# Four emptied pipes a unit on TensorE in the second edge loop

## The edit

Each of TensorE's four groups in a unit of the second loop (the radials of three tiles, the radials of two tiles, the edge sums, the turned sums) now ends with a `drain`, and the drain gives the group's signal. Before, one drain stood behind both groups of radials, and the last matmul of the edge sums and of the turned sums gave the signal. The radials' one semaphore becomes two, one for x and one for y. VectorE waits for each half's signal before the products of that half, and ScalarE waits for the second half's. The matmuls, their order and their data stay as they are.

```diff
--- before.py
+++ after.py
@@ -763,7 +763,7 @@
         hidden_ready, hot_ready, rho_ready = sem("hidden_ready"), sem("l1_hot_ready"), sem("rho_ready")
         window_ready, apart_ready = sem("l1_window_ready"), sem("apart_ready")
         dots_ready, turns_ready, inputs_ready = sem("dots_ready"), sem("turns_ready"), sem("inputs_ready")
-        radials_ready = sem("radials_ready")
+        radial_ready = [sem("radial_x_ready"), sem("radial_y_ready")]
         prods_ready = [sem("prods_x_ready"), sem("prods_y_ready")]
         along_ready, full_ready, summed, red_ready = sem("along_ready"), sem("full_ready"), sem("l1_summed"), sem("red_ready")
         turned, added = sem("l1_turned"), sem("l1_added")
@@ -841,7 +841,7 @@
                         h = 0 if u < DIST[0][1] else 1
                         act.wait_ge(dist_landed[h], (g + 1) * 16)
 
-                        act.wait_ge(radials_ready, freed(g, u))
+                        act.wait_ge(radial_ready[1], freed(g, u))
                         act.activation(hidden[s][0:HID, :].rearrange("h (j p) -> h j p", p=P), dist[u].rearrange("h (p j) -> h j p", j=G), ACT.Relu, bias=b1c[HID * h:HID * (h + 1), 0:1],
                                        scale=w1c[HID * h:HID * (h + 1), 0:1]
                                        ).then_inc(hidden_ready, 1)
@@ -866,7 +866,8 @@
         @block.tensor
         def _(pe):
             pe.wait_ge(w_ready, 1)
-            pe.sem_inc(radials_ready, CREDIT)
+            for h in range(2):
+                pe.sem_inc(radial_ready[h], CREDIT)
             passes = load_passes(pe, keep)
 
             def radials(g, u):
@@ -877,7 +878,7 @@
                     pe.wait_ge(prods_ready[h], g * U + (u + CREDIT))
                     for j in range(tiles):
                         pe.matmul(radial[h][:, j, 0:R], hidden[s][:, (j0 + j) * P:(j0 + j + 1) * P], w2p[:, :], start=True, stop=True)
-                pe.drain().then_inc(radials_ready, 1)
+                    pe.drain().then_inc(radial_ready[h], 1)
 
             def sum_edges(g, u):
                 s = SLOT[u]
@@ -886,18 +887,18 @@
                 pe.wait_ge(added, freed(g, u))
                 for j in range(G):
                     for k in range(2):
-                        last = pe.matmul(sums_ps[s][k * WINDOW:(k + 1) * WINDOW, 0:HALF], hot[s][:, j, :],
-                                         prods[s][:, j, MUL + 16 * k:MUL + 16 * (k + 1), :].rearrange("e o i -> e (o i)"),
-                                         start=(j == 0), stop=(j == G - 1))
-                last.then_inc(summed, 1)
+                        pe.matmul(sums_ps[s][k * WINDOW:(k + 1) * WINDOW, 0:HALF], hot[s][:, j, :],
+                                  prods[s][:, j, MUL + 16 * k:MUL + 16 * (k + 1), :].rearrange("e o i -> e (o i)"),
+                                  start=(j == 0), stop=(j == G - 1))
+                pe.drain().then_inc(summed, 1)
 
             def turn(g, u):
                 s = SLOT[u]
                 pe.wait_ge(red_ready, done(g, u))
                 for k in range(2):
-                    last = pe.matmul(sums_ps[s][k * 32:(k + 1) * 32, TURN:TURN + WINDOW], red[s][:, :], ident[:, k * WINDOW:(k + 1) * WINDOW],
-                                     start=True, stop=True)
-                last.then_inc(turned, 1)
+                    pe.matmul(sums_ps[s][k * 32:(k + 1) * 32, TURN:TURN + WINDOW], red[s][:, :], ident[:, k * WINDOW:(k + 1) * WINDOW],
+                              start=True, stop=True)
+                pe.drain().then_inc(turned, 1)
 
             with pe.Fori(0, passes) as p:
                 radials(p * B, 0)
@@ -985,7 +986,7 @@
                 if h == 0:
                     dve.wait_ge(inputs_ready, done(g, u))
                     dve.wait_ge(summed, freed(g, u))
-                    dve.wait_ge(radials_ready, done(g, u) + CREDIT)
+                dve.wait_ge(radial_ready[h], done(g, u) + CREDIT)
                 comp = rows[u][:, j0:j0 + tiles, :].rearrange("e t (k w) -> e t k w", w=16)
                 ra = radial[h][:, :, 0:RA].rearrange("e t (o i) -> e t o i", i=16)
                 dve.tensor_tensor(prods[s][:, j0:j0 + tiles, 0:16, 0:16], ra, comp[:, :, 0:1, :].to_broadcast([P, tiles, 16, 16]), ALU.mult)
```

## The computation

```python
edge_index = jnp.stack([src, dst])
x = _layernorm(x + _L0_gnn_ref(x, edge_attr_2, L0_gnn_weight, L0_gnn_root_w, L0_gnn_root_b, edge_index), axis=-1)
x = _layernorm(x + _L1_gnn_ref(x, edge_weight, edge_attr_3, edge_index, ...), axis=-1)

def _L1_gnn_ref(features, abs_distances, rel_vec, edge_index, w1, b1, w2, b2):
    src, dst = (edge_index[0], edge_index[1])
    R = jax.nn.relu(abs_distances[:, None] @ w1 + b1) @ w2 + b2      # 64 hidden, 384 radials of an edge
    Y = spherical_harmonics(rel_vec)
    Fj = features[src]
    ...
            Rb = R[:, r_off:r_off + sz].reshape(E, mo, mi, n_lf)
            Fb = Fj[:, _F_OFFS[j]:_F_OFFS[j + 1]].reshape(E, mi, 2 * li + 1)
            for k, lf in enumerate(range(abs(lo - li), lo + li + 1)):
                C = _W3J[lo, lf, li]
                Yf = Y[:, lf * lf:(lf + 1) * (lf + 1)]
                acc = acc + _NORM[i] * jnp.einsum('euv,ef,evi,ofi->euo', Rb[..., k], Yf, Fb, C)
    ...
    out = jnp.zeros((features.shape[0], msg.shape[1]), dtype=features.dtype)
    out = out.at[dst].add(msg)
    return out
```

## The kernel as it stood

| | |
|---|---|
| time, median of three runs | 8068.08 us (8067.74 to 8072.55) |
| the profiled execution | 8068.83 us, span 8067.0 us |
| TensorE matmuls, busy in the whole span | 6619.3 us (82%) |
| VectorE busy in the whole span | 5837.2 us (72%) |
| GpSimd busy in the whole span | 5941.5 us (74%) |
| ScalarE busy in the whole span | 2788.2 us (35%) |
| units of the second loop | 625 |

### Profiler output for the unedited kernel

The page is one execution under the profiler, slowest core; times in us unless marked ns, Lnnn a source line. Parts: engine busy times, 40 slices in busy tenths (PEclk is TensorE's granted clock), DMA queues, the critical chain, the costliest instruction groups (busy, mean ns, idle before and its releaser), DMA issues. The chain is left out here.

```text
span 8067.0 us, 123958 instructions
## 1 busy us (share of the span) xinstructions
PE 6619.3 (82%) x30415; PEld 3561.9 (44%) x30415; DVE 5837.2 (72%) x14821; ACT 2788.2 (35%) x7061; POOL 5941.5 (74%) x6257
## 2 busy tenths in 40 slices
PE   7666677667666666666699999999999999999998
PEld 3333333333333333333355555555555555555555
DVE  5444444444444444444599999999999999999999
ACT  1111111111111111111355555555555555555554
POOL 7777777777777777777577777777777777777774
PEclk9888888888888888888799999999999999999999
DMA  2111111111111111111233233323333333233332
GB/s 34 16 16 16 16 16 16 16 16 16 16 16 16 16 16 16 16 16 16 53 65 64 63 64 64 64 63 63 65 64 63 63 65 64 63 63 65 65 63 54
DMA packets 640188, 331.75 MB, mean 41 GB/s; under 512 B 522097, under 2 KB 572412, under 8 KB 639918
## 3 DMA queue, kind: packets, MB, share of 16 engines
q0 software_dynamic: 200000, 205.20, 14.7%
q10 hardware_dynamic: 266000, 112.04, 6.9%
q1 hardware_dynamic: 174168, 14.29, 1.7%
HBM read 324.65 MB, written 6.40 MB: 41 GB/s over the span
## 5 line engine op out<-in xcount | busy, mean ns | idle before, releaser
L575 PE MATMUL sums_all<-spread,hot 128*64 128x289 f32 x6250 | 2201.4, 513 | 1193.2 <-issue 645.1
L453 DVE TENSOR_TENSOR spread<-own_ps,rows 128x1440 f32<-128x1440 f32 x625 | 1036.1, 1658 | 1732.9 <-DMA rows<-in_x,idx_b 999.1
L164 POOL DMA_INDIRECT rows<-table_dram,idx_a x1875 | 1791.8, 956 | 669.9 <-issue 668.4
L164 POOL DMA_INDIRECT rows<-in_x,idx_a x1875 | 1769.9, 944 | 582.9 <-issue 570.5
L575 PEld LDWEIGHTS sums_all<-spread,hot 128*64 128x64 f32 x6250 | 1001.1, 169 | 2090.9 <-issue 1726.2
L889 PE MATMUL sums_ps<-prods,hot 128*64 128x272 f32 x12500 | 1570.3, 396 | 180.4 <-issue 140.3
L164 POOL DMA_INDIRECT rows<-table_dram,idx_b x1250 | 1199.4, 960 | 422.5 <-issue 421.2
L164 POOL DMA_INDIRECT rows<-in_x,idx_b x1250 | 1179.7, 944 | 380.9 <-issue 379.7
L879 PE MATMUL radial_x<-w2p,hidden 128*128 128x384 f32 x3750 | 1380.3, 504 | 36.7 <-ACT hidden L845 34.2
L889 PEld LDWEIGHTS sums_ps<-prods,hot 128*64 128x64 f32 x12500 | 951.1, 136 | 882.9 <-DVE acc L1026 229.4
L667 ACT ACTIVATE flat<-sums_all 64x289 f32<-64x289 f32 x625 | 254.5, 407 | 2882.4 <-PE sums_all L575 2879.6
(11 more groups left out here) (148 smaller groups left out, 4637.7 us busy)
## 6 DMA issues: line engine op xcount, KB each, us to landing
dist_ab<-in_edge_weight ACTq DMA_DIRECT2D x125, 480.0 KB
dist_ab<-in_edge_weight ACTq DMA_DIRECT2D x125, 320.0 KB
rows<-in_x,idx_a POOLq DMA_INDIRECT x1875, 2.4
rows<-table_dram,idx_a POOLq DMA_INDIRECT x1875
rows<-in_x,idx_b POOLq DMA_INDIRECT x1250, 2.4
rows<-table_dram,idx_b POOLq DMA_INDIRECT x1250
vec_s<-in_edge_attr ACTq DMA_DIRECT2D x125, 37.5 KB
idx_a<-in_src SPq DMA_DIRECT2D x251, 7.5 KB
```

The source lines that it names most:

```text
L164: pool.indirect_dma_start(out=rows[u][:, j, 0:width], out_offset=None, in_=table, in_offset=bass.IndirectOffsetOnAxis(ap=idx[u // 3][:, u ...
L453: dve.tensor_tensor(spread[s][:, :, 0:K].rearrange("e t (k c) -> e t k c", c=C), basis[s].unsqueeze(3).to_broadcast([P, G, 9, C]), rows[u] ...
L575: last = pe.matmul(sums_ps[s][0:WINDOW, 0:K + 1], hot[s][:, j, :], spread[s][:, j, :], start=(j == 0), stop=(j == G - 1))
```

## A guess before measuring

TensorE was taken to bound the second loop; three added drains at 1.02 us a unit lengthen it by 640 us (1.14 us: 712 us over 625 units), giving 8720 us, between 8560 and 8860.

## On the chip

Slower: a run takes 7.5% more time than it did.

The changed kernel takes 8671.79 us (median, 8670.56 to 8673.85) against 8068.82 us before in the same comparison: 1.0747 times as long, 95% interval 1.0735 to 1.0759, so 603 us slower. The profiled execution has a span of 8670.6 us.

The account below looks back on a forecast made before the run.

Parts of the forecast that it names:

- TensorE sets the pace, and nothing absorbs more time on it: Second loop: TensorE, busy 955.82 of 1000 us, waits for no other engine; each later step starts after the drain.
- Products start earlier, and that is worth nothing: VectorE's first products start 1.45 us earlier, behind radial_x alone; this can remove its wait, but a unit doesn't wait for VectorE.
- Each new drain costs the lost overlap and the gap of the present one: Three new drains on TensorE: 0.30 us overlap lost together, plus 0.24 to 0.28 us gap each; 1.02 to 1.14 us a unit.
- fewer waits behind a drain make its gap shorter: Behind the new drains stand fewer semaphore waits, so the gap may be an estimated 0.24 us instead of 0.28 us.
- The way to the other side: Gap ahead of edge sums is their three waits', new drains free, VectorE's wait goes: about 7946 us; faster 0.07.
- the forecast's reserve for a lower clock: TensorE in the second loop: a lower granted clock with more gaps would lengthen the kernel beyond the forecast's sum.

## Looking back

### Why the prediction was right

The change made the kernel 603 us slower because TensorE, which sets the pace of the second loop, can no longer run one group of matmuls into the next: three more times in each of the 625 units it waits until its pipe is empty, and only then starts on the next group's waits and register work and, for radial_y, on its first weights. A unit takes it 7.43 us instead of 6.46 us. The mean steps from the start of one group to the start of the next, in us, read off the timelines between 5000 and 5900 us (over 100 units each), show it:

| step | before | changed | one drain more: after radial_x / turned sums / edge sums | four drains, waits moved ahead of them | no drain |
|---|---|---|---|---|---|
| radial_x to radial_y | 2.04 | 2.26 | 2.28 / 2.02 / 2.03 | 2.27 | 2.05 |
| radial_y to edge sums | 1.74 | 1.83 | 1.83 / 1.74 / 1.74 | 1.63 | 1.54 |
| edge sums to turned sums | 2.44 | 2.63 | 2.44 / 2.44 / 2.63 | 2.60 | 2.44 |
| turned sums to radial_x | 0.24 | 0.71 | 0.24 / 0.73 / 0.33 | 0.50 | 0.24 |
| a unit | 6.46 | 7.43 | 6.79 / 6.93 / 6.73 | 7.00 | 6.26 |
| kernel | 8069 | 8672 | 8275 / 8361 / 8237 | 8412 | 7955 |

The unit grew by 0.97 us; over 625 units that makes 606 us where 603 us were measured. ("Waits moved ahead" is the second of two such kernels, in which the radials' waits stand two groups ahead. The kernels with a drain more after radial_x and with no drain have the changed kernel's two signals for the radials.)

**TensorE sets the pace, and nothing absorbs more time on it.** Right. The forecast read it from TensorE idling only behind its own drain while VectorE waited for that drain. It left out that 9.3 us of this idle time, in 30 of 155 units, are put down to a wait for VectorE's additions; these gaps, 0.31 us each, lie at the same place and are as long as the others, so the sum was not touched. With three more drains all but some 36 us of TensorE's idle time in the loop ends by itself and not on another engine (33.6 of them are one wait at its start), and VectorE waits 1.19 us in every unit, where it waited 0.24 us in four of five. With no drain at all the kernel took 7955 us, and VectorE, 987.78 of 1000 us busy, had become as full as TensorE.

**Products start earlier, and that is worth nothing.** Right. With the two signals for the radials and of the three new drains only that behind radial_x, the kernel was 208 us slower, which TensorE's longer steps make up alone (209 us), and VectorE's wait ahead of its first products rose from 130.9 to 343.5 us over the loop.

**Each new drain costs the lost overlap and the gap of the present one.** Right in sum, wrong in its parts. The forecast put the same gap of 0.24 to 0.28 us behind each drain and added 0.30 us of lost overlap, 1.02 to 1.14 us a unit and a likeliest time of 8720 us. Measured were 0.97 us and 8672 us, inside the range of 8560 to 8860 us. The mean gaps behind the new drains are 0.08 us (radial_x), 0.12 us (edge sums) and 0.40 us (turned sums), and the step behind radial_y grew by 0.09 us, which the forecast did not have. So two gaps were put two to three and a half times too large and one too small: together they are 0.60 us where the forecast had 0.72 to 0.84 us. The lost overlap is 0.30 us, as forecast. That the sum came so close is in part luck, as the errors nearly cancelled. The 0.09 us lie in radial_y's own group, which takes 1.55 us with a drain ahead of it and 1.45 us without; radial_x's group became 0.02 us shorter.

**What makes a gap.** The forecast guessed that fewer waits behind a drain make its gap shorter, and that guess does not hold by the number of waits: two stand behind the turned sums, where the gap is 0.33 us inside a turn of the loop, and three ahead of the edge sums, where it is 0.28 us. That the work behind a drain makes the gap was tested. When the waits and their register work were moved ahead of the drains, with all four drains kept, the gap of 0.28 us ahead of the edge sums became 0.08 us, and inside a turn of the loop every gap was 0.08 or 0.09 us; the kernel took 1.0417 times as long as before (8412 us) instead of 1.0747 times. What is left is the most that the drains themselves can cost here: the steps of that kernel are longer than before by 0.23 us (radial_x to radial_y), 0.16 us (edge sums to turned sums) and, inside a turn of the loop, 0.15 us (turned sums to radial_x), 0.54 us a unit or 338 us for the three new drains. The rest of the change's price is work behind the drains that used to hide behind running matmuls: mostly ahead of radial_x (0.71 - 0.39 = 0.32 us a unit, 200 us). In it is the end of a turn of the loop, with its branch: 0.38 us more than in the other units, once in five units, 47 us. Branch and register work were not told apart there. The longer group of radial_y is another 0.09 us a unit, 56 us.

The Trainium skill, in "TensorE: Matmul & The Clock Gate", section "Step-by-step: what each phase is for", says of a matmul's last phase (④, the emptying of the array) that the sequencer "doesn't wait for ④ — as soon as it commits to the engine, it pops the next instruction". The trace agrees: the three groups of the kernel before that have no drain in front start 0.07 to 0.16 us ahead of the modelled end of the group in front, and with a drain 0.08 us or more behind it. That the work behind a drain also comes to a stop is what the kernels with moved waits show.

**The way to the other side** was that the gap ahead of the edge sums belonged to their three waits, so that new drains would be free and the kernel would take 7946 us. It fell: without any drain in the loop (7955 us) the same three waits left the edge sums starting on the average 0.06 us behind radial_y and mostly with no gap at all, where they had started 0.29 us behind it. These waits cost time only behind a drain.

**The clock** stayed at 1.00 (2.4 GHz) from 5000 to 6000 us, inside the second loop, in all kernels, with TensorE busy between 881.84 and 986.11 of 1000 us, so the forecast's reserve for a lower clock was not needed.

**The parts do not quite add up**, though it had been expected that they would. One drain more behind radial_x costs 208 us, behind the turned sums 294 us and behind the edge sums 162 us, 664 us together. The last was expected at 8155 to 8195 us and measured 8237 us. The last two each bring the end of the loop's turn into the open, 48 and 54 us, and together they bring it out only once, so the sum counts it twice.

### What to carry to other kernels

On an engine that sets the pace, a drain costs its own step even if nobody waits for its signal, and the group behind it pays: read the step from start to start across it, not the wait of whoever takes the signal. Price it as the emptying (0.15 to 0.23 us here) plus every wait, register operation and branch that stands between the drain and the next matmul. Where a drain must stay, put those ahead of the last matmul of the group in front, unless that group is short and itself stands behind a drain. An earlier signal for a second engine was worth nothing here, where the signalling engine was the limit.

### What the runs showed of the hardware

- The end of a turn of the loop, where its branch stands, costs TensorE nothing that shows while it runs ahead of its matmuls: the step over it is 0.24 us, as elsewhere. With a drain one or two groups ahead of it that step is 0.38 to 0.49 us longer than in the other units (0.67 against 0.24 us with a drain behind the edge sums, 1.03 against 0.65 us with one behind the turned sums, 0.88 against 0.39 us with four drains and the waits moved ahead).
- Waits that are already satisfied are not free in the middle of a short group between two drains: the radials' waits and register work, put ahead of the last matmul of the turned sums, made that group 0.52 us long instead of 0.30 us, in a unit where the last of what they wait for had ended 1.9 us before the group began (6026.50 and 6028.40 us). Put ahead of the last matmul of the edge sums they did not show, and the kernel was 130 us faster.
- The one drain of the kernel before was itself dear. With no drain, and with the changed kernel's two signals for the radials, the kernel took 0.9865 of its time (0.9848 to 0.9881), 112 us less. The step from radial_y to the edge sums, where that drain had stood, fell by 0.20 us, some 125 us over the loop. No kernel with one signal and no drain was measured, so what the second signal does there is open.
